# AdaLN attention and ternary feed-forward on eight cores: the embedding for two chunks at a time and the second tile's output in two banks

### Which function is being tuned?

```python
scale_shift = emb @ W_emb + b_emb
scale, shift = jnp.split(scale_shift, 2, axis=-1)
xn = _rms_norm(x, g_norm) * (1.0 + scale) + shift
qkv = xn @ W_qkv
...
q = _rms_norm(q, g_q)
k = _rms_norm(k, g_k)
logits = jnp.einsum('bhqd,bhkd->bhqk', q, k) * d ** (-0.5)
attn = jax.nn.softmax(logits, axis=-1)
...
y = o + o @ W_out
h = jax.nn.silu(bitlinear(y, w1)) * bitlinear(y, w3)
return x + bitlinear(h, w2)
...
def bitlinear(x, w):
    return jnp.einsum('bsd,hd->bsh', act_quant(x), weight_quant(w))
```

### What was edited?

The embedding now works on two feature chunks at a time. Its weights are laid out anew, so that the blocks of 32 partitions hold blocks of output features and no longer chunks of `cond`; all four chunks of `cond` are added up in one bank by TensorE. VectorE turns the bank in blocks of 32 by 32 (`turn_e`) and makes scale and shift for two chunks with three instructions. The steps `keep_e` and `sum_e` are gone. The filler matmuls go from 49+7+4+2 to 49+8+19+8+2. The down projection of the second tile goes to two banks with 256 columns each (`out`, `outr`), and the final `add` of each half waits only for its own bank. The order of steps of every engine, the order of the loads and the banks are new.

```diff
     "sp": """
-        load_x 0 / load_x 1 / load_emb 2 / load_qkv 6 / load_emb 3 / load_emb 0 / load_qkv 2 / load_emb 1 / load_qkv 3
-        load_qkv 1 / load_qkv 0 / load_qkv 5 / load_qkv 7 / load_qkv 9 / load_qkv 11 / load_qkv 4 / load_qkv 10
-        load_qkv 8 / load_ffn 5 / load_ffn 3 / load_ffn 4 / load_ffn 0 / load_ffn 2 / load_ffn 1 / load_ffn 7
-        load_ffn 6 / load_ffn 9 / load_out 0 / load_ffn 11 / load_ffn 8 / load_ffn 10 / store 0 / store 1 / store 2
-        store 3
+        load_x 0 / load_x 1 / load_emb 2 / load_emb 3 / load_qkv 3 / load_emb 0 / load_emb 1 / load_qkv 7 / load_qkv 2
+        load_qkv 0 / load_qkv 6 / load_qkv 1 / load_qkv 5 / load_qkv 4 / load_qkv 10 / load_qkv 11 / load_ffn 0
+        load_qkv 8 / load_qkv 9 / load_ffn 6 / load_ffn 1 / load_ffn 2 / load_ffn 4 / load_ffn 7 / load_ffn 3
+        load_ffn 5 / load_out 0 / load_ffn 9 / load_ffn 10 / load_ffn 8 / load_ffn 11 / store 1 / store 0 / store 3
+        store 2
     """,
     "pool": """
-        x_lo 2 / x_lo 0 / w_lo 9 / w_hi 11 / w_lo 10 / w_lo 11 / w_lo 8 / round 1 / round 3 / round 2 / eye 2 / eye 0
-        round 0 / eye 3 / round 6 / round 5 / round 4 / round 7 / round 11 / round 10
...
     "pe": """
-        warm 49 / emb 2 / warm 7 / turn_x 3 / turn_x 2 / sum_e 2 / turn_x 1 / turn_x 0 / emb 3 / warm 4 / qb 13
-        sum_e 3 / warm 2 / emb 0 / qa 12 / qa 13 / sum_e 0 / qa 5 / qa 4 / emb 1 / qb 12 / qb 5 / qb 4 / sum_e 1 / qa 6
-        qa 7 / qb 7 / qb 6 / qa 1 / qa 0 / qb 2 / qb 1 / qb 0 / qa 2 / qa 3 / qb 3 / qb 10 / qa 14 / qb 15 / qb 11
-        qa 11 / qb 14 / qa 10 / qa 8 / qa 9 / qb 8 / qb 9 / qa 15 / qa 18 / turn_qk 0 / qb 18 / turn_qk 1 / qb 20
-        qb 22 / qa 22 / qa 16 / qb 23 / smax 1 / qb 16 / qa 20 / qb 19 / qb 21 / qb 17 / turn_qk 2 / smax 0 / turn_qk 3
-        qa 19 / qa 21 / smax 2 / qa 17 / qa 23 / smax 3 / turn_m 0 / st 1 / total 0 / st 0 / turn_m 1 / den 1 / st 2
-        den 0 / pv 1 / st 3 / total 1 / pv 0 / pv 2 / den 2 / den 3 / proj 1 / pv 3 / proj 0 / total 2 / proj 2 / proj 3
-        proj 7 / proj 6 / proj 4 / turn_y 0 / proj 5 / gate_up 0 / gate_up 1 / gate_up 4 / gate_up 2 / gate_up 5
-        turn_y 1 / gate_up 3 / gate_up 10 / gate_up 12 / gate_up 13 / gate_up 8 / gate_up 11 / gate_up 9 / gate_up 6
-        gate_up 7 / turn_h 2 / turn_h 0 / turn_h 1 / out 2 / out 0 / out 1 / turn_h 5 / turn_h 6 / turn_h 4 / turn_h 3
-        out 5 / out 6 / out 4 / out 3
+        warm 49 / emb 2 / warm 8 / turn_x 0 / turn_x 1 / turn_x 3 / emb 3 / turn_x 2 / warm 19 / emb 0 / warm 8 / qb 6
+        qb 7 / emb 1 / qa 7 / qa 6 / qa 14 / warm 2 / qa 5 / qb 15 / qb 14 / qb 5 / qa 4 / qb 4 / qb 0 / qb 1 / qa 1
+        qa 0 / qa 2 / qb 2 / qb 3 / qa 3 / qa 12 / qa 8 / qa 11 / qb 11 / qb 10 / qb 9 / qb 8 / qb 13 / qa 10 / qb 12
+        qa 13 / qa 15 / qa 9 / qb 22 / qb 23 / qb 20 / turn_qk 1 / turn_qk 0 / qa 16 / qa 20 / smax 1 / qb 18 / qb 16
+        qb 17 / qa 22 / qa 18 / qa 21 / qa 17 / smax 0 / turn_qk 3 / turn_qk 2 / qa 23 / qb 19 / qb 21 / smax 2 / qa 19
+        turn_m 0 / smax 3 / st 1 / st 0 / turn_m 1 / total 0 / den 1 / total 1 / st 2 / den 0 / st 3 / pv 0 / den 2
+        pv 1 / den 3 / pv 3 / pv 2 / proj 1 / proj 0 / total 2 / proj 3 / proj 2 / proj 6 / proj 4 / proj 7 / turn_y 0
+        proj 5 / gate_up 0 / gate_up 4 / gate_up 5 / gate_up 1 / gate_up 2 / turn_y 1 / gate_up 3 / gate_up 12
+        gate_up 10 / gate_up 11 / gate_up 13 / gate_up 6 / gate_up 7 / gate_up 8 / gate_up 9 / turn_h 0 / turn_h 2
+        turn_h 1 / out 0 / out 1 / out 2 / turn_h 6 / turn_h 5 / turn_h 3 / out 6 / outr 6 / outr 5 / out 5 / turn_h 4
+        out 3 / outr 3 / outr 4 / out 4
     """,
 }
...
 BANKS = {
-    "emb": [2, 2, 0, 5], "sum_e": [2, 2, 2, 5], "turn_x": [4, 3, 1, 0], "qkv": [6, 0, 5, 1, 6, 3],
-    "turn_qk": [0, 3, 7, 4], "smax": [0, 6, 5, 1, 0, 2, 4, 7, 4, 6, 7, 2, 2, 0, 1, 5],
-    "st": [0, 6, 5, 2, 6, 4, 7, 3, 4, 6, 1, 3, 3, 0, 2, 5], "turn_m": [6, 4], "pv": [1, 6], "den": [7, 5],
-    "proj": [1, 5], "total": [0, 7, 5], "turn_y": [1, 6], "gate_up": [1, 6, 3, 5, 1, 1, 1, 5, 5, 3, 6, 1, 1, 3],
-    "turn_h": [3, 6, 1, 2, 5, 6, 3], "out": [1, 6],
+    "emb": [0, 0], "turn_x": [1, 2, 4, 3], "qkv": [4, 3, 0, 5, 3, 2], "turn_qk": [1, 4, 7, 5],
+    "smax": [3, 1, 0, 4, 1, 4, 6, 7, 7, 4, 5, 6, 2, 5, 0, 3],
+    "st": [1, 2, 0, 3, 6, 7, 1, 4, 4, 1, 0, 5, 1, 2, 6, 3], "turn_m": [1, 6], "pv": [4, 2], "den": [7, 1],
+    "proj": [7, 1], "total": [4, 6, 1], "turn_y": [7, 4], "gate_up": [7, 7, 2, 1, 2, 4, 1, 4, 1, 2, 7, 2, 4, 4],
+    "turn_h": [1, 7, 4, 2, 2, 4, 7], "out": [1, 7, 6],
 }
 
 
@@ -112,6 +113,10 @@
         return [("proj", k // 4)]
     if name == "out":
         return [("out", PARTS[k][0])]
+    if name == "outr":
+        return [("out", 2)]
+    if name == "emb":
+        return [("emb", k // 2)]
...
-        with nc.sbuf_tensor("emb_sb", [P, KC, KC, 2 * P], F32) as emb_sb, \
-                nc.sbuf_tensor("emb_part", [P, KC, 2 * P], F32) as emb_part, \
+        with nc.sbuf_tensor("emb_sb", [P, 2, KC, QUADS, P], F32) as emb_sb, \
                 nc.sbuf_tensor("squares", [P, 2, 512], F32) as squares:
...
+        emb_col = sb("emb_col", [P, 2, P])
+        mod_sum = sb("mod_sum", [P, KC])
...
-                    sp.dma_start(emb_sb[:, k, :, :], w_emb[k, :, :, :]).then_inc(emb_loaded[k], 16)
+                    sp.dma_start(emb_sb[:, k // 2, 2 * (k % 2):2 * (k % 2) + 2, :, :], w_emb[k, :, :, :, :]).then_inc(emb_loaded[k], 16)
...
                 elif name == "mod_x":
                     act.wait_ge(*filled("turn_x", k))
-                    act.wait_ge(*drained("sum_e", k))
+                    act.wait_ge(mod_chain, 3 * count("dve", "mod", k // 2))
                     act.activation(x_mod[:, k, :], bank[BANK["turn_x", k]][:, 0:TOKENS], ACT.Identity,
                                    bias=mod_shift[:, k:k + 1], scale=mod_scale[:, k:k + 1])\
                        .then_inc(empty[BANK["turn_x", k]], 2)
                 elif name == "x_hi":
                     act.wait_ge(*drained("turn_x", k))
                     act.copy(x_hi[:, k, :], x_mod[:, k, :]).then_inc(READY[name]["act"], 1)
-                elif name == "keep_e":
-                    act.wait_ge(*filled("emb", k))
-                    act.copy(emb_part[:, k, :], bank[BANK["emb", k]][:, 0:2 * P]).then_inc(empty[BANK["emb", k]], 2)
                 elif name == "w_hi":
                     act.wait_ge(wqkv_loaded[k], 16)
                     act.copy(unit(w_qkv_hi, k), unit(w_qkv_raw, k)).then_inc(READY[name]["act"], 1)
...
                     ins.then_inc(full[BANK[name, k]], 1)
                 elif name == "emb":
 
+
+                    pair, part = divmod(k, 2)
+                    use = ("emb", pair)
                     if count("pe", name, k) == 1:
                         pe.wait_ge(pack_loaded, 16)
+                    first, last = first_of((name, k)), last_of((name, k))
                     pe.wait_ge(emb_loaded[k], 16)
-                    wait_free(name, k)
-                    for c in range(KC):
-                        ins = pe.matmul(bank[BANK[name, k]][HD * c:HD * c + HD, 0:2 * P], cond_cols[:, c, :],
-                                        emb_sb[:, k, c, :], start=True, stop=True)
-                    ins.then_inc(full[BANK[name, k]], 1)
-                elif name == "sum_e":
-
-                    if count("pe", name, k) == 1:
-                        pe.wait_ge(pick_made, 1)
-                    pe.wait_ge(*drained("emb", k))
-                    wait_free(name, k)
-                    for j in range(2):
-                        ins = pe.matmul(bank[BANK[name, k]][:, j:j + 1], emb_part[:, k, j * P:(j + 1) * P],
-                                        pick_col[:, 0:1], start=True, stop=True)
-                    ins.then_inc(full[BANK[name, k]], 1)
+                    if first:
+                        wait_free(*use)
+                    for c in range(2 * part, 2 * part + 2):
+                        for r in range(QUADS):
+                            ins = pe.matmul(bank[BANK[use]][HD * r:HD * r + HD, 0:P], cond_cols[:, c, :],
+                                            emb_sb[:, pair, c, r, :], start=first and c == 2 * part,
+                                            stop=last and c == 2 * part + 1, skip_group_check=True)
+                    if last:
+                        ins.then_inc(full[BANK[use]], 1)
...
-                elif name == "out":
+                elif name in ("out", "outr"):
+
                     t, lo, hi = chunks_of(k)
-                    use = ("out", t)
+                    use = uses_of((name, k))[0]
                     first, last = first_of((name, k)), last_of((name, k))
                     if first:
                         wait_free(*use)
@@ -788,9 +790,10 @@
                     for p, (w_lo, w_hi) in enumerate(W2_PIECES):
                         if w_lo < hi and lo < w_hi:
                             pe.wait_ge(*made("clip", 8 + p))
```

(71 more changed lines are left out.)

5 lines of the change are left out of this document (removed).

### What does the profiler show before the change?

How to read it: one execution, slowest core, us unless ns; L and a number is a source line. 1 busy time by engine, 2 the same in 40 slices (tenths; PEclk the granted TensorE clock), 3 DMA queues, 4 the chain that set the end, 5 groups by cost and what they waited for, 6 DMA issues and landing times.

```text
span 84.6 us, 1905 instructions; the slowest of 8 cores (82.9 to 84.6 us)
## 1 busy us (share of the span) xinstructions
PE 78.3 (93%) x628; PEld 49.2 (58%) x628; DVE 63.2 (75%) x154; ACT 57.8 (68%) x99; POOL 23.8 (28%) x27
## 2 busy tenths in 40 slices
PE   4999999999999999999779996999999999989950
PEld 3778675858888867765656473635443356443510
DVE  3145064589898899799887986985879799998940
ACT  4430121496985998896999699975689798997300
POOL 5000003030266920000059477995405100000000
PEclk9999999999999999999999999999999999999999
DMA  2899999999999999993999989400000000000033
GB/s 21 276 212 320 286 350 258 329 313 359 337 309 309 343 322 327 312 362 161 209 280 281 310 254 347 197 0 0 0 0 0 8 0 0 0 4 0 0 124 124
DMA packets 5192, 16.17 MB, mean 191 GB/s; under 512 B 576, under 2 KB 1216, under 8 KB 5056
## 3 DMA queue, kind: packets, MB, share of 16 engines
q1 hardware_dynamic: 5040, 15.99, 60.6%
q10 hardware_dynamic: 144, 0.07, 0.3%
HBM read 15.54 MB, written 0.52 MB: 190 GB/s over the span
## 4 chain that ended last, share of the span: by engine, by line
PE 90%; ACT 3%; issue 2%; DVEq 1%; DVE 0%; ACTq 0%
PE bank L593 12%; PE bank L770 11%; PE bank L729 10%; PE bank L742 9%; PE bank L634 7%; PE bank L640 7%; PE bank L636 7%; PE bank L792 6%; PE bank L702 5%; PE bank L678 5%; PE bank L610 3%; PE bank L664 2%; PE bank L620 2%; PE bank L711 1%; PE bank L600 1%
## 5 line engine op out<-in xcount | busy, mean ns | idle before, releaser
L450 POOL TENSOR_SCALAR w_int<-w_raw,w_scale 128x1408 int16<-128x1408 f32 (+2 forms) x10 | 14.1, 1422 | 18.9 <-DVE w_scale L961 13.2
L533 ACT ACTIVATE junk<-w_raw 128x1408 int8<-128x1408 f32 (+2 forms) x9 | 12.2, 1357 | 0.7 <-DMA w_raw<-in_w 0.7
L593 PE MATMUL bank<-ones 128*128 128x256 bf16 x62 | 10.4, 340 | 1.1 <-DVE ones L1067 1.1
L920 DVE TENSOR_REDUCE top<-bank 128x2 f32<-128x512 f32 x16 | 9.9, 683 | 0.8 <-PE bank L678 0.7
L770 PE MATMUL bank<-w_raw,y_t 128*128 128x512 bf16 (+3 forms) x56 | 10.4, 333 | 0.1
L634 PE MATMUL bank<-w_qkv_hi,x_hi 128*128 128x512 f32 x24 | 9.9, 411 | 0.0
L593 PEld LDWEIGHTS bank<-ones 128*128 128x128 bf16 x62 | 7.3, 123 | 3.9 <-DVE ones L1067 1.1
L636 PE MATMUL bank<-w_qkv_hi,x_lo 128*128 128x512 f32 x24 | 9.4, 392 | 0.0
L524 ACT ACTIVATE probs_t<-bank 128x512 f32<-128x512 f32 x16 | 8.3, 610 | 1.1 <-PE bank L711 0.9
L872 DVE TENSOR_TENSOR w_qkv_lo<-w_qkv_raw,w_qkv_hi 128x512 fp32r<-128x512 f32 x8 | 5.9, 752 | 3.6 <-ACT w_qkv_hi L490 3.5
L640 PE MATMUL bank<-w_qkv_lo,x_hi 128*128 128x512 f32 x24 | 8.1, 410 | 0.0
(11 more groups left out here) (117 smaller groups left out, 144.4 us busy)
## 6 DMA issues: line engine op xcount, KB each, us to landing
w_raw<-in_w SPq DMA_DIRECT2D x8, 704.0 KB, 17.7
w_qkv_raw<-in_w_qkv SPq DMA_DIRECT2D x12, 256.0 KB, 11.8
w_raw<-in_w SPq DMA_DIRECT2D x3, 768.0 KB, 13.6
emb_sb<-in_w_emb SPq DMA_DIRECT2D x4, 512.0 KB, 8.8
wout_raw<-in_w_out SPq DMA_DIRECT2D x1, 1024.0 KB, 10.0
x_in<-in_x SPq DMA_DIRECT2D x2, 256.0 KB, 3.2
w_raw<-in_w SPq DMA_DIRECT2D x1, 512.0 KB, 11.8
out<-x_in SPq DMA_DIRECT2D x4, 128.0 KB, 1.9
```

Source lines behind the costliest of these rows:

```text
L450: pool.tensor_scalar(int_piece(k), flat(src), w_scale[:, m:m + 1], 0.0, ALU.mult, ALU.add)\
L533: act.activation(junk[:, n % 2, 0:flat(src).shape[1]], flat(src), ACT.Abs, accum_out=abs_part[:, k:k + 1]).then_inc(READY[name]["act"], 1)
L593: pe.matmul(bank[WARM_BANK][:, 0:2 * P], ones_b[:, 0:P], ones_b, start=True, stop=True)
L920: dve.tensor_reduce(top[:, half, t, HD * r:HD * r + 2], halves(bank[BANK["smax", k]][:, :]), AX.X, ALU.max, negate=True).then_inc(empty[BA ...
```

### How fast was the old version?

| | before |
|---|---|
| median of 3 runs | 86.53 us (86.47 to 86.83) |
| the profiled execution's own time | 86.43 us |
| its span, slowest core | 84.6 us (cores: 82.9 to 84.6) |
| TensorE busy | 78.3 us, 93% of the span |
| VectorE busy | 63.2 us, 75% |
| ScalarE busy | 57.8 us, 68% |
| GpSimd busy | 23.8 us, 28% |
| share of TensorE in the chain that ended last | 90% |
| granted TensorE clock, mean | 1.00 |

### What was predicted before the run?

The prediction took TensorE to bound the kernel where the change acts, with no idle time in QKV. It summed 86.53 + 0.8 - 0.4 + 0.1 - 0.1 = 86.9 us, range 85.8 to 87.8 us.

### Did it help?

Run time went up by 2.1%.

| | before | after |
|---|---|---|
| all runs | 86.63 us median (86.47 to 86.83, 4 runs) | 89.38 us median (88.03 to 90.72, 4 runs) |
| ratio to before | | 1.021, 95% interval 1.015 to 1.027 |
| profiled execution's own time | 86.43 us | 88.03 us |
| span of the slowest core (all cores) | 84.6 us (82.9 to 84.6) | 86.2 us (83.4 to 86.2) |
| TensorE, VectorE, ScalarE, GpSimd busy | 78.3, 63.2, 57.8, 23.8 us | 78.2, 63.0, 58.3, 17.8 us |

The ratio is of the undisturbed runs of both (after: 88.03 and 88.17 us); in the two others (90.6 and 90.7 us) one core had a mean clock of 0.981. The kernel is slower by 2.1% (1.5 to 2.7%); the profiled executions differ by 1.6 us.

The account below looks back on a forecast made before the run.

Parts of the forecast that it names:

- some 0.7 us of that should come back: Around the old sum_e steps and lone early qb step: fillers swallow small stalls, 0.7 us off the net +1.5 us.
- the front: Up to the end of QKV: 24 more fillers +2.9 us, four sum_e steps gone -1.4 us, leaving about +0.8 us after swallowed stalls.
- the first two terms: TensorE's list up to the end of QKV: 24 fillers cost about 2.9 us, four sum_e steps save about 1.4 us.
- The middle: From 40 to 50 us: new orders of softmax and maxima may win or lose some tenths, put at -0.1 us.
- idle time taken out of the softmax: Case for a faster kernel: new orders take most of TensorE's 1.07 us idle from 40 to 50 us, -0.9 us.
- The end: After the second tile's down projection goes to two banks: -0.4 us from an overlapped add, +0.1 us from narrower matmuls.
- The last add after the last matmul: At the kernel's end: one of two adds runs beside the last four half-width matmuls, about 0.4 us off.
- The narrower matmuls: Second tile's down projection: half-width matmuls have a little more overhead, 0.1 us.

### Why was the prediction wrong?

The prediction was 86.9 us with a range up to 87.8 us; the kernel took 88.0 and 88.2 us where every core kept its clock, by the ratio 2.1% more than before.

**The main cause.** QKV ends 1.4 us later (30.6 us after the first 49 fillers, before 29.2 us), and TensorE's later work passes that on. It was tested on the kernel before alone: 12 fillers ahead of its first QKV step made QKV end 1.1 us later, the mean span of the eight cores 1.2 us longer (longer waits for instructions near 50 us are in this) and the time 1.3% longer (0.1 to 2.5%). In the changed kernel the delay comes from the new front. Before, the first QKV step needed the embedding of one chunk and stood 3.84 us after the first fillers; the QKV matmuls ran on from 5.4 us, with the other chunks' embedding between them. Now they begin at 6.6 us. Three parts of that could be told apart. With the new embedding alone in the old kernel the first step came at 4.9 us, since it needs both loads of a pair and their matmuls (+1.1 us). With the new orders and 24 fillers left out it came at 5.98 us, held by one chain: the turn of the embedding's bank (0.32 us), a high part of QKV weights (0.31 us), scale and shift, the modulation of the tokens (0.57 us), their high part (0.29 us) and a low part of weights (0.61 us), the two weight steps in VectorE's list among the others (+1.1 us), while TensorE sat idle for up to 1.5 us. The last 0.6 us is fillers that nothing needed for the operands. Inside these parts lie 8 fillers ahead of the pair's second embedding step: with all fillers behind the first 49 made narrow that step came 0.63 us earlier, the first QKV step at 5.35 us and the end of QKV at 29.3 us, on the cores that kept their clock and did not wait for weights.

**The step that failed: "some 0.7 us of that should come back".** The prediction counted the front as +2.9 us of fillers, -1.4 us of the two matmuls that added up each chunk's embedding (`sum_e`), and then took off 0.7 us for small stalls that the fillers would swallow, which left +0.8 us. Measured was +1.4 us. The 0.7 us was not in any row, and the stalls around the old steps were too short for it: 12 fillers added to the old kernel swallowed 0.2 us.

That the first two terms make +1.5 us, so near the measured +1.4 us, is luck. The 24 more fillers take 2.6 us, but with them left out the end of QKV came only 0.9 us earlier, on cores at full clock; so they cost 0.9 us there and not 2.9 us. And with as many fillers as before, the end of QKV was still 0.5 us later than in the old kernel and not 1.4 us earlier. The prediction took the fillers for a pure cost and put the wait that the pair makes for its first QKV step at nothing, and the two errors nearly cancel. Leaving the 24 out gave no shorter time, and on three cores the granted clock fell to 0.50.

**The middle: -0.1 us predicted, the sign right and the size too small.** From the end of QKV to the end of gate and up, the cores without a wait for instructions (see below) need 34.2 us and before 34.8 to 35.4 us, 0.7 to 0.8 us less. The way there is not the one that the prediction thought possible, idle time taken out of the softmax: up to the first projection matmul TensorE now idles 1.48 us and before 1.07 us on such cores. The first exp starts 3.57 us after the end of QKV, before 3.44 us, though two passes over weights (2.66 us) and not one now stand there ahead of it on ScalarE. Up to the first projection matmul it takes 0.87 us more, since all steps that multiply the softmax with v now stand ahead of it (one of them, 1.0 us, stood behind it before), and from there on 1.5 us less. The net is the gain of the new orders; which of them makes it was not tested.

**The end: -0.3 us predicted, +0.3 us measured.** The last add after the last matmul was sized right: 0.52 us instead of 0.92 us, and with one bank put back it was 0.92 us again. The narrower matmuls, put at 0.1 us, cost under 0.05 us. What was missed are the new orders just before it. From the end of gate and up to the last output matmul 7.6 us pass, before 6.9 us, and with one bank put back it was still 7.6 us. TensorE waits there 0.35 us for the first copy of the turned h (before 0.18 us) and 0.22 us for the second tile's rounded h (before not at all), and the second tile's transposes come in two parts of 0.79 and 0.34 us, before 0.89 us in one.

**The term that the sum lacked.** The slowest core sets the time. At about 50 us TensorE waits for a block of instructions on some cores, up to 1.48 us in the changed kernel and up to 1.24 us in the one before (0.70 us on its slowest core). With the last weights' loads held back, so that the DMA queues were empty of them in time, it was gone on all eight cores. Between the slowest cores of the two profiles it makes 0.6 us of difference. A row of the old profile had shown it, an idle time of 0.7 us with no releaser, and the sum did not use it. With these terms the 1.5 us between the two slowest spans (84.6 and 86.2 us) add up: +1.46 in front, +0.87 and +0.6 up to the projection, -1.4 up to the end of gate and up, +0.76 - 0.40 + 0.1 behind, and -0.46 since core 0 reached its first embedding matmul earlier than core 7 before.

What stays open: why core after core has its code block at another moment, so how often the slowest core will be one with a long wait; and how the embedding by pairs would do with an order in which its chain is shorter, which wasn't tried.

### What carries over to other kernels?

When two small steps are merged into one that needs both inputs, look at when the first consumer can start, not at what the merged step saves: here 1.4 us of matmuls were saved and the first QKV step came 2.1 us later even with the fillers cut, 2.8 us with them. Fillers ahead of a step can cover a wait; before they are booked as cost, find the chain that they cover. Those beside the chain cost little (24 of them, 2.6 us of matmuls, moved the end of QKV by 0.9 us), those ahead of a step of the chain delay it, and without them the clock may fall, as it did on three of eight cores here. On eight cores read the waits of every core and take the slowest one's into the sum.

### What did the runs show of the hardware?

TensorE can run dry of instructions although 16 KB blocks of code are loaded ahead. The wait stands at a nearly fixed count of instructions (851 to 861 matmuls and weight loads, in seven kernels). In the changed kernel it hits the cores on which the code packet starts at 47.4 us or later, while the DMA queues are 98% busy with weights. With the last weights' loads held back, so that the queues ran empty of weights between 42 and 44.8 us, the packet started at 45.2 us at the latest and no core waited. The Trainium skill, "Runtime: NRT & Kernel Launch", section "Instruction fetch mechanics", says that the sequencer streams code in blocks of 256 instructions through a DMA queue of its own, and that crossing a block is mostly hidden. The trace agrees on the 16 KB packets and their own queue; where the queues are full of weights it was not hidden, with 1.48 us in the changed kernel and 2.03 us on one core of the kernel with one output bank.

TensorE's granted clock fell from 1.00 to 0.80 and then 0.50 (1.2 GHz) after a stretch of 2 us in which it had been busy for 0.93 us, and it was back at 1.00 at 20 us. That run had 24 fillers fewer. It does not always fall: in the same run a core that had been busy for 0.97 us of the same 2 us, and one that had been busy for 0.47 us of the next 2 us, stayed at 1.00. The 19 and 8 fillers of the changed kernel cover just this stretch, and there the clock stayed at 1.00.

The clock also fell behind waits for code. In the old kernel with the new embedding alone, two cores waited 1.17 us, and 0.50 followed. Core 4 (the last number but two is the clock):

```profile
50.00:52.00 2.00, 0.83 (x19) 0.71 (x16) 0.55 (x1) 1.17 (x4) 1.54 (x2) 1.00 0.99 270
52.00:54.00 2.00, 2.00 (x25) 1.13 (x23) 0.90 (x5) 1.44 (x3) 0.00 (x0) 0.71 0.89 277
54.00:56.00 2.00, 2.00 (x24) 1.05 (x20) 1.38 (x4) 2.00 (x4) 1.62 (x2) 0.50 0.12 45
```

From the end of QKV to the first projection matmul these two cores took 18.8 us, and a core that waited 0.91 us and kept its clock 16.9 us. In the old kernel with 12 fillers more one core fell to 0.50 after 1.34 us and another stayed at 1.00 after 1.35 us, and in the changed kernel waits of 1.22 and 1.48 us left the clock at 1.00 in the execution that was traced. What decides between them no run here shows.
